# Cross-attention and routed experts, one core: the last batch's routing in two passes, the setup products and first key sums moved

## The chip, the cores and the metric

One core of one Trainium2 chip runs the whole program in one launch. The metric is the device time of one execution in microseconds (us), lower is better. TensorE is called PE here, VectorE DVE, ScalarE ACT, GpSimd POOL, and SyncE, whose queue issues most transfers, SP.

## What is computed

For each of 16 batches, 512 token rows of width 256 attend to 1,601 context rows, then go through an expert layer with 8 experts:

```python
x = x + attention(layernorm(x), ctx, ctx, mask)      # Q = xn@Wq+bq, K = ctx@Wk+bk, V = ctx@Wv+bv,
                                                     # softmax(mask(Q@K^T)/16) @ V, layer norm, gamma, beta
xt = layernorm(x).reshape(8192, 256)
gates = softmax(xt @ wg); e = argmax(gates)          # one expert for each row
pos = running count of rows of the same expert       # over all rows, in order
keep = pos < 1024; slot = e*1024 + min(pos, 1023)
disp[slot] += xt * keep
h = relu(disp @ w1[e] + b1[e]); eo = h @ w2[e] + b2[e]
x = x + eo[slot] * (gate * keep)
```

Everything is float32. The kernel splits each matrix operand into a high and a low part and multiplies three times (high by high, high by low, low by high).

## The kernel before, in words

**Attention.** `attention()` works in steps of one tile (128 token rows), four tiles to a batch, `t` from FIRST_STEP = -4 to LAST_STEP = NT + QT = 68. Every engine runs its own `step(at)` in order, and semaphores tie the engines together. In step `t`, PE multiplies the scores of tile `t` (L930 to L932 through `score_chunk`, four chunks), transposes the probabilities of tile `t-1` (L984, `probs_turn`) and multiplies them with the context (`attend`), and finishes tile `t-2` (`attn_turn`, `value_product`) and tile `t-3` (`xn2` transposes L1089, router logits L1097). Once in a batch it also turns the next batch's normalised tokens (L1011, `xn_turn`, quarter `r == 1`) and multiplies them by Wq times Wk transposed (`qk_product`, `r == 2`). All results except scores and attention output go through three PSUM banks, `turn[0..2]`, handed out in rotation in the order of the list TURNS, which `turn_groups(t)` writes out. PE takes a bank once the group three places earlier has been read.

**What ACT, DVE and POOL do.** ACT copies each turned result as the high part (L511), makes the mask (L543, `mask_prep`), exponentiates (L605), rounds the context to its high part (`ctxT_high` L517, `ctx_high` L526 and L528 in three parts), normalises the next batch's tokens (L553, `tokens_norm`) and sums the key bias products (L561, `kb_sums`). DVE subtracts for the low parts (L655, L657, L703), masks scores and takes their row maximum (L780, one custom instruction), subtracts the key bias from it (L773 makes it for a batch, L790 applies it), and does statistics and routing. POOL makes the reciprocal square roots as powers (L443, L450, L465), multiplies tokens by the key bias (L474), makes the context's low parts (`low_part`, L434 and L437) and issues the scatters (L488).

**Setup.** Weights arrive in `probs`. PE turns Wq and Wk (L940), ACT copies them into the space of `mask_in` (L639), PE multiplies them (L946), and then makes all bias products: L952 for the query bias, L954 for one constant, L956 for the key bias row. Then come the first tokens' transposes (L1011). Because `mask_in` holds the turned weights, SP issues the first mask only when the bias products are done (L362, after the wait of `t == -1`). In step -1 DVE takes the statistics of the second batch's tokens (`token_stats` L680, `token_moments` L688 and L691, POOL L443, `token_shift` L696), and ACT sums the first batch's key products.

**Routing.** `router(at, part)` and `places(at)` on DVE run once per batch, in quarter 3 of the step three tiles behind: row maximum, one-hot choice, a product on PE with a triangular matrix that counts (L1079 to L1083), then slot numbers (L878) and the gate (L882). POOL then writes each tile's rows (256 values, mean, reciprocal deviation, gate, token number) to `slots` in DRAM with one indirect transfer for each tile (L488): for most batches two in quarter 0, one in quarter 1, one in quarter 2 (SCATTERED); for the last batch all four in step 68.

**Experts.** `experts()` loads rows of 512 slots (L1198), normalises them (L1338), transposes (L1380), splits (L1259, L1303) and multiplies with w1 and w2 (L1348 to L1350, outputs `hps` and `acc`) in 128 units. The low parts of the first expert's w1 and w2 are made by POOL after its last attention step (L499, L501). Their high parts are made by ACT in step 64 (L586, L589). The first unit waits for both halves of the rows' low part (`x_lo`).

## Time and profile before

| What | Value |
|---|---|
| Time, median of 3 runs | 1293.47 us (1292.24 to 1295.87) |
| The profiled execution's own time | 1294.21 us |
| Its span, first to last instruction | 1292.4 us |
| PE busy | 1235.4 us, 96% of the span |
| DVE busy | 978.5 us, 76% |
| ACT busy | 758.2 us, 59% |
| POOL busy | 564.5 us, 44% |
| DMA, mean over the span | 141 GB/s |

The page counts an engine as busy while it computes. Its chain of waits starts at the last instruction and follows back to what released each one. Where PE is busy without a break, the rest of the kernel does not set the time there. The places to look at are those where PE is idle or runs its matmuls at a lower clock.

### The profile page before, as it was taken

The page shows a single profiled execution, that of the slowest core. Times are in us where ns is not written, and L with a number is a line of the kernel's source. Part 1 is how long each engine was busy: PE and PEld are TensorE (multiplying, and loading weights), DVE is VectorE, ACT ScalarE, POOL GpSimd, SP SyncE. Part 2 cuts the span into 40 slices and gives each one's busy share as a digit, 9 for nine tenths or more (in the row PEclk, how much of TensorE's full clock was granted, in tenths as well). Part 3 has the DMA queues.
Part 4 walks back from the last instruction along what each step waited for, and adds up shares of the span by engine and source line. Part 5 has one row for each costly group of instructions (what it writes and reads, how often), then busy time and mean ns, then how long its engine had stood idle before and what let it go on. Part 6 is the DMA issues. An engine that isn't in the chain of part 4 may idle for free.

```text
span 1292.4 us, 23725 instructions
## 1 busy us (share of the span) xinstructions
PE 1235.4 (96%) x8625; PEld 1166.0 (90%) x8625; DVE 978.5 (76%) x2376; ACT 758.2 (59%) x1431; POOL 564.5 (44%) x548
## 2 busy tenths in 40 slices
PE   6899999999999999999999999992999999999997
PEld 5899999999999999999999999992899999999996
DVE  4678887888878887888778887864687687777774
ACT  5677776777777676777777776660234334334331
POOL 3243445444544435444453445426064255345342
PEclk9899999999999999999999999995899999999999
DMA  6967635436345364462644525422231231231200
GB/s 200 297 206 233 222 109 196 174 130 215 129 168 198 102 232 144 142 219 78 225 151 156 200 98 184 139 88 93 70 114 51 93 115 65 83 127 66 74 30 13
DMA packets 96964, 181.93 MB, mean 141 GB/s; under 512 B 8880, under 2 KB 76822, under 8 KB 96720
## 3 DMA queue, kind: packets, MB, share of 16 engines
q1 hardware_dynamic: 90704, 166.31, 38.3%
q0 software_dynamic: 6144, 14.09, 2.9%
q8 instruction: 70, 1.15, 0.4%
q14 instruction: 46, 0.38, 0.1%
HBM read 149.38 MB, written 33.82 MB: 142 GB/s over the span
## 4 chain that ended last, share of the span: by engine, by line
PE 79%; ACT 10%; DVE 6%; issue 2%; DMA 1%; POOL 1%; SPq 0%; POOLq 0%; DVEq 0%; ACTq 0%
PE scores L930 7%; PE turn L984 7%; PE scores L932 6%; PE scores L931 6%; PE hps L1348 5%; PE acc L1348 5%; PE hps L1349 5%; PE hps L1350 5%; PE acc L1349 5%; PE acc L1350 5%; PE outp L932 4%; PE outp L930 4%; PE outp L931 4%; ACT probs L605 4%; PE turn L1097 2%
## 5 line engine op out<-in xcount | busy, mean ns | idle before, releaser
L930 PE MATMUL outp<-ctx_hi,probsT_hi 128*128 128x256 f32 (+1 forms) x832 | 240.4, 289 | 0.0
L932 PE MATMUL outp<-ctx_hi,probsT_lo 128*128 128x256 f32 (+1 forms) x832 | 233.2, 280 | 0.0
L931 PE MATMUL outp<-ctx_lo,probsT_hi 128*128 128x256 f32 (+1 forms) x832 | 232.7, 280 | 0.0
L1262 ACT ACTIVATE hid_hi<-hid 128x512 fp32r<-128x512 f32 x128 | 81.0, 633 | 237.2 <-DVE hid L1310 237.2
L930 PE MATMUL scores<-ctxT_hi,qkT_hi 128*128 128x402 f32 x512 | 199.1, 389 | 6.9 <-DVE rowmax L780 5.3
L655 DVE TENSOR_TENSOR probsT_lo<-turn,probsT_hi 128x512 fp32r<-128x512 f32 (+1 forms) x256 | 149.8, 585 | 45.9 <-ACT probsT_hi L511 43.3
L931 PE MATMUL scores<-ctxT_lo,qkT_hi 128*128 128x402 f32 x512 | 177.9, 347 | 0.0
L932 PE MATMUL scores<-ctxT_hi,qkT_lo 128*128 128x402 f32 x512 | 177.9, 347 | 0.0
L511 ACT ACTIVATE probsT_hi<-turn 128x512 fp32r<-128x512 f32 (+1 forms) x256 | 131.4, 514 | 70.3 <-PE turn L984 61.1
L1310 DVE TENSOR_SCALAR hid<-hps,room 128x512 f32<-128x512 f32 x128 | 95.7, 748 | 86.3 <-PE hps L1350 85.8
L930 PEld LDWEIGHTS outp<-ctx_hi,probsT_hi 128*128 128x128 f32 (+1 forms) x832 | 156.8, 188 | 0.7
L931 PEld LDWEIGHTS outp<-ctx_lo,probsT_hi 128*128 128x128 f32 (+1 forms) x832 | 156.7, 188 | 0.7
L932 PEld LDWEIGHTS outp<-ctx_hi,probsT_lo 128*128 128x128 f32 (+1 forms) x832 | 156.1, 188 | 0.0
L450 POOL TENSOR_TENSOR row<-ve,halves 128x1 f32<-128x1 f32 x64 | 35.9, 561 | 263.0 <-DVE ve L766 262.9
L1348 PE MATMUL acc<-ctx_hi,hid_hi 128*128 128x256 f32 x512 | 146.8, 287 | 1.0 <-DVE hid_lo L1315 0.9
L1349 PE MATMUL acc<-ctx_lo,hid_hi 128*128 128x256 f32 x512 | 144.1, 281 | 0.0
L1350 PE MATMUL acc<-ctx_hi,hid_lo 128*128 128x256 f32 x512 | 143.5, 280 | 0.0
L605 ACT ACTIVATE probs<-probs,negmax 128x1608 f32<-128x1608 f32 x64 | 104.9, 1639 | 48.2 <-DVE negmax L790 48.2
L984 PE MATMUL turn<-ident,probs 128*128 128x128 f32 (+1 forms) x832 | 132.8, 273 | 0.3 <-DVE probsT_lo L655 0.3
L465 POOL TENSOR_TENSOR rstd<-ve,halves 128x1 f32<-128x1 f32 x64 | 46.2, 722 | 177.4 <-DVE ve L810 177.4
L543 ACT ACTIVATE mask_neg<-mask_in,masked 128x804 bf16<-128x804 uint32 (+1 forms) x128 | 122.3, 956 | 0.0
L434 POOL TENSOR_TENSOR ctx_lo<-ctx_lo_raw,ctx_hi 128x768 fp32r<-128x768 f32 (+2 forms) x48 | 114.9, 2395 | 3.9 <-ACT ctx_hi L526 3.4
(160 smaller groups left out, 3322.3 us busy)
## 6 DMA issues: line engine op xcount, KB each, us to landing
mask_in<-in_mask_BxSxS_ik SPq DMA_DIRECT2D x64, 800.5 KB, 4.4
ctxT_lo_raw<-in_ctx_1024T SPq DMA_DIRECT2D x32, 804.0 KB, 7.1
room<-in_L_ffn_w SPq DMA_DIRECT2D x16, 1024.0 KB, 5.6
ctx_lo_raw<-in_ctx SPq DMA_DIRECT2D x16, 640.0 KB, 7.4
slots<-blank SPq DMA_DIRECT2D x8, 1040.0 KB, 9.7
rows<-slots SPq DMA_DIRECT2D x16, 520.0 KB, 3.4
room<-in_x SPq DMA_DIRECT2D x16, 512.0 KB, 9.5
ctx_lo_raw<-in_ctx SPq DMA_DIRECT2D x16, 512.0 KB
```

Source lines behind the costliest of these rows:

```text
L434: last = g.tensor_tensor(out=ctx_lo[par][:, j0:full, :], in0=ctx_raw[par][:, j0:full, :], in1=ctx_hi[par][:, j0:full, :].bitcast(F32), op= ...
L511: a.activation(out, in_, kw.pop("func", ACT.Copy), **kw).then_inc(S["turn_evac"], 1)
L543: made = a.activation(mask_neg[:, k0:k1], mask_in[:, k0:k1].bitcast(U32), ACT.Relu, bias=masked[:], scale=-MASKED)
L605: a.activation(probs[:], probs[:], ACT.Exp, bias=negmax[:, t % 2:t % 2 + 1], accum_out=rowsum[:, t % 2:t % 2 + 1]).then_inc(S["exp_done"], 1)
L655: ins = TT(out=out, in0=psum, in1=hi.bitcast(F32), op=ALU.subtract)
L930: mm(out, w_hi, m_hi, start=first, stop=False)
L931: mm(out, w_hi, m_lo, start=False, stop=False)
L932: return mm(out, w_lo, m_hi, start=False, stop=last)
L984: last = nc.tensor.transpose(bank[0:n, o:o + P], probs[:, j * P:j * P + n], ident[:])
L1348: mm(out, w_hi, m_hi, start=first, stop=False)
L1349: mm(out, w_hi, m_lo, start=False, stop=False)
L1350: return mm(out, w_lo, m_hi, start=False, stop=last)
```

## The change

1. **First step.** The turned Wq and Wk go to the space of the two `row` buffers and no longer to `mask_in`, so SP no longer waits before the first mask. The query bias product becomes a group of its own (`qbias`) in step -3, after both token transposes. The key bias products (`biases`) move to step -2, after the second query product. ACT's high part of Wv moves behind the second query copy of step -2, and POOL's low part of it to step -3's place. DVE waits for it (`wv_lo_set`) before it masks the first scores.
2. **First key sums.** The first batch's key sums move on ACT from step -1 to step 0, behind the masks. The key bias of the first batch (`key_bias`) moves on DVE behind the first masking instruction. The second batch's token statistics move from step -1 to step 0, behind the first row maximum's negation, POOL's power with them, and ACT's `tokens_norm` behind the first exponential.
3. **Last batch.** Routing runs twice for batch 15: in step 66 (EARLY_STEP) with the first three tiles, whose rows are scattered then, and in step 67 with all four, after which only the fourth tile is scattered in step 68. In step 66 the counting product comes between the `xn2` transposes and the logits. In both passes the gate is made ahead of the counts. Batch 14's four scatters all go to step 64.
4. **First expert's low parts.** w1's is made by DVE at the end of step 64, w2's by DVE after its last step, once all scatters have landed.
5. **Experts.** In the first unit of each group PE waits for the rows' low part half by half.

```diff
+EARLY_STEP = NT + 2
+def router_pass(t):
+    if t == EARLY_STEP:
+        return NB
+    if t % QT == 3 and batch_ok(t // QT - 1):
+        return t // QT + (t > EARLY_STEP)
+    return 0
...
-SETUP_TURNS = [("setup", 0, 0), ("setup", 0, 1), ("product", 0, 0), ("biases", 0, 0)]
+SETUP_TURNS = [("setup", 0, 0), ("setup", 0, 1), ("product", 0, 0)]
...
+        wq_t, wk_t = (row[n][:].rearrange("p i w -> p (i w)")[:, 0:KT * D].rearrange("p (k n) -> p k n", k=KT)
+                      for n in range(2))
...
-                    if t == -1:
-                        sp.wait_ge(S["turn_full"], TURN_NO[("biases", 0, 0)] + 1)
...
-                if t == FIRST_STEP:
+                if t in (FIRST_STEP, 0):
                     token_rstd(at, 1)
-                if t == FIRST_STEP:
+                if t == FIRST_STEP + 1:
                     pool.wait_ge(S["wv_hi_set"], 1)
...
+                    if b == NB:
+                        scatter(k, range(QT) if r == 0 else ())
+                    elif b < NB:
+                        scatter(k, SCATTERED[r])
+                if t in (EARLY_STEP, LAST_STEP):
+                    early = t == EARLY_STEP
+                    pool.wait_ge(S["token_set"], NB)
+                    pool.wait_ge(S["slot_ready"], NB if early else NB + 1)
+                    pool.wait_ge(S["gate_done"], NB if early else NB + 1)
+                    scatter((NB - 1) % 2, range(QT - 1) if early else (QT - 1,))
...
             ATTENTION.run(pool, step)
-            pool.wait_ge(W["w1_hi_set"], HB)
-            g.tensor_tensor(out=w1_lo, in0=w1_in, in1=w1_hi.bitcast(F32), op=ALU.subtract).then_inc(W["w1_lo_set"], HB)
-            pool.wait_ge(W["w2_hi_set"], HB)
-            g.tensor_tensor(out=w2_lo, in0=w2_in, in1=w2_hi.bitcast(F32), op=ALU.subtract).then_inc(W["w2_lo_set"], HB)
...
                     ctx_high((b + 1) % 2, 1, at.count(lambda t: t // QT + 2))
-                    kb_sums(at, 0, 2)
+                    if b >= 0:
+                        kb_sums(b + 1, 0, 2)
+                if t == 0:
+                    kb_sums(0, 0, QT)
...
-                if batch_ok(b + 1) and r == 0 and t > FIRST_STEP:
+                if batch_ok(b + 1) and r == 0 and t > 0:
                     tokens_norm(at)
...
+                if t == FIRST_STEP + 2:
+                    act.wait_ge(S["weights_in"], 32)
+                    a.activation(wv_hi[:], wv[:], ACT.Copy).then_inc(S["wv_hi_set"], 1)
...
+                if t == 0:
+                    tokens_norm(at)
...
+                if t == 0:
+                    dve.wait_ge(S["wv_lo_set"], 1)
                 if tile_ok(t):
...
+                    if t == 0:
+                        key_bias(at)
...
+                if t == 0:
+                    for i in range(QT):
+                        token_stats(at, i, 1)
+                    token_moments(at, 1)
+                    token_shift(at, 1)
                 if tile_ok(t - 3):
                     normalise(at)
+                if t == EARLY_STEP:
+                    for part in (3, 4):
+                        router(at, part)
...
+                if t == NT:
+                    dve.wait_ge(W["w1_hi_set"], HB)
+                    TT(out=w1_lo, in0=w1_in, in1=w1_hi.bitcast(F32), op=ALU.subtract).then_inc(W["w1_lo_set"], HB)
...
             ATTENTION.run(dve, step)
+            dve.wait_ge(W["w2_hi_set"], HB)
+            dve.wait_ge(scatter_done[(NB - 1) % 2], 16 * NT // 2)
+            TT(out=w2_lo, in0=w2_in, in1=w2_hi.bitcast(F32), op=ALU.subtract).then_inc(W["w2_lo_set"], HB)
...
                 if batch_ok(b + 1) and r == 1:
                     xn_turn(at, 1)
+                if t == FIRST_STEP + 1:
+                    qbias_product(at)
...
                 if batch_ok(b + 1) and r == 2:
                     qk_product(at, 1)
+                if t == FIRST_STEP + 2:
+                    kbias_product(at)
...
                     last.then_inc(S["turn_full"], 1)
+                if t == EARLY_STEP:
+                    places_product(at)
                 if tile_ok(t - 1):
                     attend(at, 10, JT)
...
-                    if hb == 0:
-                        pe.wait_ge(S["x_lo"], at.count(lambda n: KT * (n // HB + 1)))
...
                     for k in range(KT):
+                        if hb == 0:
+                            pe.wait_ge(S["x_lo"], at.count(lambda n: KT * (n // HB) + k + 1))
```

## Rows read from the trace of the kernel before

**Rows 1.** Busy by stretch: PE, PEld, DVE, ACT, POOL (us), granted clock, DMA share, GB/s.

```profile
50.00:64.00 14.00, 14.00 (x97) 13.30 (x96) 10.52 (x18) 10.41 (x16) 4.62 (x3) 1.00 0.99 306
```

**Rows 2.** The chain of waits at the start: start us, us, what.

```profile
13.30 1.50 PE turn L952 x8
...
15.66 1.92 PE turn L956 x4
```

**Rows 3.** Instructions in order of time, start of the kernel: start us, us, engine, line.

```profile
20.69 0.79 PE L930 MATMUL turn<-xnT_hi,mqk_hi 128*128 128x512 f32 x1 [1.41 <-DVE xnT_lo L655]
27.02 0.45 PE L930 MATMUL scores<-ctxT_hi,qkT_hi 128*128 128x402 f32 x1 [1.56 <-DVE qkT_lo L657]
28.84 1.81 ACT L543 ACTIVATE mask_neg<-mask_in,masked 128x804 bf16<-128x804 uint32 x2
29.96 5.22 POOL L434 TENSOR_TENSOR ctx_lo<-ctx_lo_raw,ctx_hi 128x1280 fp32r<-128x1280 f32 x2
30.03 2.87 DVE L696 SCALAR_TENSOR_TENSOR shiftx<-mvx,rstdx 128x4 f32<-128x4 f32 x1 [1.13 <-POOL rstdx L443]
32.82 2.39 DVE L773 TENSOR_SCALAR kb<-kb_sum,bqk 128x4 f32<-128x4 f32 x1
32.94 2.07 ACT L553 ACTIVATE room<-room,shiftx,rstdx 128x256 f32<-128x256 f32 x4 [1.03 <-DVE shiftx L696]
35.13 1.82 DVE L780 CUSTOM_DVE_ANT_0 probs<-scores,mask_neg 128x1608 f32<-128x1608 f32 x1
37.01 0.70 PE L930 MATMUL scores<-ctxT_hi,qkT_hi 128*128 128x402 f32 x1 [5.30 <-DVE rowmax L780]
37.31 1.64 ACT L605 ACTIVATE probs<-probs,negmax 128x1608 f32<-128x1608 f32 x1 [2.30 <-DVE negmax L790]
...
40.28 0.60 ACT L511 ACTIVATE probsT_hi<-turn 128x512 fp32r<-128x512 f32 x1 [1.24 <-PE turn L984]
...
45.36 0.26 ACT L511 ACTIVATE probsT_hi<-turn 65x128 fp32r<-65x128 f32 x1
```

**Rows 4.** The same view later: the same key bias instruction of another batch.

```profile
189.91 0.22 DVE L773 TENSOR_SCALAR kb<-kb_sum,bqk 128x4 f32<-128x4 f32 x1
```

**Rows 5.** The same view around the last scatters and the first expert rows.

```profile
874.38 1.04 POOL L488 DMA_INDIRECT slots<-row,slot  x1 [0.18 <-issue]
...
876.91 0.42 DVE L655 TENSOR_TENSOR attnT_lo<-turn,attnT_hi 128x256 fp32r<-128x256 f32 x1 [3.12 <-ACT attnT_hi L511]
...
878.75 0.56 POOL L450 TENSOR_TENSOR row<-ve,halves 128x1 f32<-128x1 f32 x1 [2.05 <-DVE ve L766]
...
889.75 0.18 DVE L882 RECIPROCAL row<-gsum 128x4 f32<-128x4 f32 x1
...
890.85 0.97 POOL L488 DMA_INDIRECT slots<-row,slot  x1 [5.68 <-DVE row L882]
...
900.11 4.50 POOL L501 TENSOR_TENSOR ctx_lo<-room,ctx_hi 128x2048 fp32r<-128x2048 f32 x1
...
908.54 0.79 PE L1348 MATMUL hps<-xT_hi,ctxT_hi 128*128 128x512 f32 x1 [1.41 <-DVE xT_lo L1303]
...
919.02 1.38 DVE L1338 TENSOR_SCALAR xn<-rows 128x256 f32<-128x256 f32 x4
```

**Rows 6.** The chain of waits into the experts: start us, us, what.

```profile
894.67 2.21 DMA slots<-row,slot
...
897.14 3.23 DMA rows<-slots
...
900.47 4.32 DVE xn L1338
```

**Rows 7.** Instructions in order of time at 208 and 219 us: POOL beside DVE.

```profile
207.92 1.04 POOL L488 DMA_INDIRECT slots<-row,slot  x1 [0.18 <-issue]
...
208.02 1.00 DVE L703 TENSOR_TENSOR ctxT_lo<-ctxT_lo_raw,ctxT_hi 128x804 fp32r<-128x804 f32 x1 [0.69 <-ACT ctxT_hi L517]
...
219.11 1.83 DVE L703 TENSOR_TENSOR ctxT_lo<-ctxT_lo_raw,ctxT_hi 128x1608 fp32r<-128x1608 f32 x1
```

More of the change, by code:

```diff
@@ L443, in token_rstd, with scatter @@
                 g.tensor_tensor(out=rstdx[:], in0=vex[:], in1=halves[:], op=ALU.pow).then_inc(S["rstdx"], 1)
+            def scatter(k, tiles):
+                for i in tiles:
+                    g.indirect_dma_start(
+                        out=slots, out_offset=bass.IndirectOffsetOnAxis(ap=slot[k][:, i:i + 1], axis=0),
+                        in_=row[k][:, i, :], in_offset=None, bounds_check=TOKENS - 1, oob_is_err=False) \
+                        .then_inc(scatter_done[k], 16)
             def step(at):
@@ L877, in places @@
-                dve.wait_ge(S["part_set"], at.count(nbatch))
-                TT(out=slot[k][:], in0=slotf[:], in1=over[:], op=ALU.add).then_inc(S["slot_ready"], 1)
-                dve.wait_ge(S["gates_done"], at.count(nbatch))
-                v.tensor_reduce(gsum[:], gates[:], AX.X, ALU.add).then_inc(S["gsum_set"], 1)
-                dve.wait_ge(S["gsum_set"], at.count(nbatch))
-                v.reciprocal(row[k][:, :, D + 2], gsum[:]).then_inc(S["gate_done"], 1)
+                if not last:
+                    if at.batch - 1 > 0:
+                        dve.wait_ge(S["token_next"], n - 1)
+                    v.tensor_copy(row[k][:, :, D + 3], token[:]).then_inc(S["token_set"], 1)
+                    dve.wait_ge(S["added_set"], n)
+                    TT(out=count[:], in0=count[:], in1=added[:], op=ALU.add).then_inc(S["count_set"], 1)
@@ new lines, in places @@
+                dve.wait_ge(S["place_set"], n)
+                if not last:
+                    TS(base[:], pick[:], -float(CAP), float(EXPERTS * CAP), ALU.mult, ALU.add).then_inc(S["base_set"], 1)
+                TS(over[:], place[:], float(CAP), NOWHERE, ALU.is_ge, ALU.mult).then_inc(S["over_set"], 1)
+                if not last:
+                    dve.wait_ge(S["token_set"], n)
+                    v.tensor_scalar_add(token[:], token[:], float(SQ)).then_inc(S["token_next"], 1)
+                    dve.wait_ge(S["count_set"], n + 1)
+                    v.tensor_copy(countb[:], count[:]).then_inc(S["countb_set"], 1)
@@ L884, in _ @@
+                dve.wait_ge(S["base_set"], n)
+                TT(out=slotf[:], in0=base[:], in1=place[:], op=ALU.add).then_inc(S["part_set"], 1)
+                dve.wait_ge(S["over_set"], n)
+                dve.wait_ge(S["part_set"], n)
+                TT(out=slot[k][:, i0:i1], in0=slotf[:, i0:i1], in1=over[:, i0:i1], op=ALU.add).then_inc(S["slot_ready"], 1)
+                if not last:
+                    gate(at, i0, i1)
             dve.wait_ge(S["consts"], 10)
@@ L1036, in qk_product, with places_product @@
                 last.then_inc(S["turn_full"], 1)
+            def places_product(at):
+                b, n = at.batch, router_pass(at.t)
+                pe.wait_ge(S["onehot_done"], n)
+                if b - 1 > 0:
+                    pe.wait_ge(S["countb_set"], b - 1)
+                bank = turn_bank(at, ("places", b - 1, 1 if n > NB else 0), at.t, QT)
+                flat = lambda a: a.rearrange("p i e -> p (i e)")
+                region = bank[:, 0:QT * EXPERTS]
+                mm(region, tri[:], flat(onehot[:]), start=True, stop=False)
+                for back in range(1, QT):
+                    mm(region[:, back * EXPERTS:], ones[:], flat(onehot[:, 0:QT - back, :]),
+                       start=False, stop=False)
+                mm(region, ones[:], countb[:].unsqueeze(1).broadcast_to([P, QT, EXPERTS]), start=False, stop=True) \
+                    .then_inc(S["turn_full"], 1)
             def attn_turn(at):
```

180 lines of the change are left out of this document (98 added, 82 removed).

## The prediction

> **What bounds the kernel now.** I first read the share of busy time by stretch: from 50 us on PE is busy without a break, 14.00 of 14.00 us [rows 1], and nothing that other engines do sets the time there. So only the start and the passage into the experts can give anything. I then read the chain of waits in those two places, and the instructions in order of time for the causes. At the start, the bias products stand between Wq times Wk and the token turns, from 13.30 to 17.58 us [rows 2]. Later PE waits 5.30 us for the first row maximum, and its next score matmul takes 0.70 us against 0.45 us ten us earlier, so the lower of its two clock levels (1.2 against 2.4 GHz) holds after that pause [rows 3]. The masking could have started when the scores ended, at 37.01 - 5.30 = 31.71 us, but starts at 35.13. DVE is held by two tiny instructions: L696 took 2.87 us for 4 columns, and L773 took 2.39 us, where it takes 0.22 us elsewhere [rows 3, 4]. Each ends when one of POOL's two large subtractions (5.22 us together, from 29.96) ends: a POOL subtraction that starts first holds such a DVE instruction until it is over. At the other end the last rows are scattered one by one, 890.85 to 894.67, then 3.23 us of loading, then the first normalisation of expert rows takes 4.32 us where four take 1.38 us elsewhere, held by POOL's low part of w2, which starts just before at 900.11 and runs 4.50 us [rows 5, 6].
>
> **Start, step by step.** Times are those of the profiled execution. The token turns start at 13.30 in place of 17.58. The query bias product (1.50) now stands behind them, while ACT and DVE split the tokens; that split ended 1.41 us after the last turn before [rows 3], so it ends at 16.4 and the product at 16.7: the first query product starts near 16.8, 3.9 us earlier than 20.69. Scores followed it by 6.33 us [rows 3] and do again: 23.1. The key bias products (15.66 + 1.92 - 14.80 = 2.8 us at the clock they had) now stand in PE's idle 1.56 us before the scores [rows 3]. At the clock of the row at 27.02 they take half, 1.4, and are hidden; at the lower clock they cost 1.2 more. I take hidden, as the row after them shows the higher level. Scores end at 31.71 - 3.9 = 27.8. The masks ended at 30.65 and get the Wv copy (no more than the 0.60 of a 512 column copy) ahead of them, so at the latest 30.65 - 3.9 + 0.6 = 27.4. SP no longer waits ahead of the first mask, so its transfer isn't later than before, and its data was there when ACT asked. Masking therefore runs from 27.8 to 29.7.
>
> Now the moved pieces. POOL has the low part of Wv (half of 1024 columns), the key product (1024 columns) and the context's low parts in its queue. At the rate of the row at 29.96, 5.22 us for 2304 columns, these are 1.2, 2.3, 1.7 (768 columns) and 2.9 (1280 columns) us. The Wv copy on ACT ends near 22.9 behind the second query copy, so POOL is done with these at 24.2, 26.6, 28.4 and 31.3. ACT's four sums are ready well before 31.3. DVE reaches the key bias at 29.7, inside POOL's last piece, and is held to 31.3, as L773 was. Row maximum less bias, then the exponential starts at 31.7 in place of 37.31: 5.6 earlier. Behind it come the second batch's statistics (about 2 us on DVE), POOL's power (1.13 [rows 3]), so 34.8; and there POOL goes straight into its third piece (1024 columns, 2.4 us), with L696 waiting beside it to 37.2. ACT's `tokens_norm`, 2.07 us, now waits for that **ahead of the first probability copy**, which so starts at 39.3 against 40.28: only 1.0 of the 5.6 us is left there. What comes back: PE has by then done all four score chunks of step 1 and three turns, so ACT's four copies (3 x 0.60 + 0.26) and the masks (1.81) go back to back and end at 43.1 against 45.62, 2.5 earlier [rows 3]. PE's own work was spread behind these copies and half of it at the lower clock, and by its own chain it gains about 3.7. Both limits meet in step 2; I take 3.4. The removed waits and the moved DVE copies of the biases cost nothing, since they lie beside PE's query products; without that cover they would be 0.6.
>
> **End, step by step.** Batch 14's four scatters in step 64 hold POOL from 874.38 for 4 x 1.27 us (1.27 = (894.67 - 890.85)/3 [rows 5, 6]) to 879.46, and behind them the power at 878.75 that the tail waits for: **+0.7**. w1's low part on DVE: 2048 columns at 1.83 us for 1608 [rows 7] is 2.3, in a pause of 3.12 us ahead of 876.91 [rows 5]. It has no row for this size, so between 1.83 and POOL's 4.50: I take 2.3 and cost it at nothing; at 4.50 it costs 1.4. It runs beside the scatters. At 208 us a scatter took 1.04 us beside a DVE subtraction of two SBUF inputs of 1.00 us [rows 7], no more than the others, so nothing is added. The Trainium skill (SBUF — State Buffer, "Who interferes with whom") says that DVE in a mode which uses both its ports keeps POOL from writing descriptors until it ends, and that a subtraction of two SBUF inputs contends only with POOL's reads; if these subtractions kept scatters back as its two-port modes do, the tail would be some 2 us later and the sum that much smaller. By its rule for subtractions, the trace agrees.
>
> The early pass (eleven small DVE instructions of about 0.2, some in the pause for POOL's power, and a PE product of 0.3 beside ACT's copy) has its slots near 887.2 by my count. POOL starts 0.9 after the gate (890.85 - 889.93 [rows 5]), so at 888.1, and its fourth scatter, due by its own slots at 890.9, waits for the three before it: 888.1 + 3 x 1.27 = 891.9 against 894.67: **-2.7**, the 0.7 included. Bounds: -3.8 when only its own slots count, -1.4 when the early pass is 1.4 late. The rows are then loaded 2.7 earlier, and w2's low part (2.3) lies on DVE inside their 3.23 us. The held normalisation falls from 4.32 to 0.4: **-3.9**. PE then starts its first unit after one half of the low part in place of both, a copy and a subtraction less: **-0.9**. The first unit starts at 908.54 - 7.5 = 901.0.
>
> **Sum.** -3.4 - 2.7 - 3.9 - 0.9 = -10.9 on a span of 1292.4. The profiled execution took 1294.21, 0.74 over the median of 1293.47; the change is subtracted from the median: **1282.6 us**.
>
> **Rivals.**
> (a) *The start gains more*: POOL's pieces happen to fall so that L773 and L696 aren't held. Then the exponential starts at 30.1 and the normalisation is over 2.4 us sooner; the start gives 5.5 to 7. For it: each race is decided by tenths of us. Against it: both lost before. 1279.5. Chance 0.15.
> (b) *The start gives almost nothing*: `tokens_norm` ahead of the probability copies, with PE's patchy work leaving it at the lower clock through step 1 (after 5.30 us of idling its matmul took 0.70 [rows 3]; there are pauses of 2.0, 2.7 and 2.4 in my schedule). Half speed over some 3 us costs 1.7 to 2, a norm that is later still takes the rest. 1285. Chance 0.22.
> (c) *The end gives less*: w1's low part overruns its pause, or w2's isn't over when the rows land and the normalisation waits again: 2 to 3 us back. 1285. Chance 0.12.
> (d) *Slower*: the bias groups' new places turn the rotation of the three banks by one for every step. If a bank's own position mattered (a write beside another engine's read), PE would lose in each of 64 steps; from 10.9/64 = 0.17 us a step the change is slower, at 0.25 it gives 1298. Against it: each group still follows the same group three places earlier, and PE has no idle time there [rows 1]. Chance 0.03.
> (e) *The change doesn't do what it says*: the scatters are bound by landing, not by issue, and the fourth lands as late as before: only 3.9 + 0.9 + 3.4 stay, 1285.5. Chance 0.05.
>
> **How the numbers follow.** The forecast has 0.43. Its own terms reach from -14 to -7.5. With (a), (b), (c) and (e) the range is 1277.5 to 1287.0. I take 0.3%, 3.9 us, as what a measurement can tell: only (d), or several losses at once, come to within that. Faster 0.94, same 0.04, slower 0.02.
>
> **What would show it.** In the changed kernel's rows: L1011 starting near 13.3; scores near 23.1; L773 taking over 1 us after the masking and L696 over 2 us; ACT's L553 ahead of the first L511 of step 1, near 39; PE without break from about 47; four L488 in a row at 874 less 3.4; the last L488 some 6 us before today's time in all; no L1338 over 0.5 us; the first L1348 at 897.6. A PE pause in steps 2 to 63, or an L1338 that is held, would prove it wrong.

## The result and the profile after

On one chip, run in turn with the kernel before, the changed kernel takes **1285.71 us** (median of 5, 1283.66 to 1285.86) against 1295.87 (median of 5, 1292.24 to 1298.45): ratio 0.9921, 95% interval 0.9900 to 0.9942, so some 10.2 us or 0.8% less. The forecast was 1282.6 with a range of 1277.5 to 1287.0; it took 10.9 us off 1293.47, the median of the first three times of before. The profiled execution has a span of 1283.9 us, 8.5 less than the 1292.4 of before, and an own time of 1285.71 against 1294.21.

The start of the changed kernel, instructions in order of time; these answer to [rows 3] and [rows 4]:

```profile
16.31 0.50 PE L1019 MATMUL turn<-xnT_hi,mqk_hi 128*128 128x512 f32 x1 [0.20 <-DVE xnT_lo L692]
...
21.73 0.45 PE L1019 MATMUL scores<-ctxT_hi,qkT_hi 128*128 128x402 f32 x1 [1.05 <-DVE qkT_lo L694]
...
23.47 1.82 ACT L570 ACTIVATE mask_neg<-mask_in,masked 128x804 bf16<-128x804 uint32 x2 [1.41 <-DMA mask_in<-in_mask_BxSxS_ik]
24.61 4.71 POOL L453 TENSOR_TENSOR ctx_lo<-ctx_lo_raw,ctx_hi 128x768 fp32r<-128x768 f32 x2
26.70 1.83 DVE L831 CUSTOM_DVE_ANT_0 probs<-scores,mask_neg 128x1608 f32<-128x1608 f32 x1 [4.63 <-PE scores L1021]
28.46 0.89 DVE L746 TENSOR_SCALAR kb<-kb_sum,bqk 128x4 f32<-128x4 f32 x1
29.26 0.53 PE L1019 MATMUL scores<-ctxT_hi,qkT_hi 128*128 128x402 f32 x1
29.64 1.64 ACT L635 ACTIVATE probs<-probs,negmax 128x1608 f32<-128x1608 f32 x1 [1.50 <-DVE negmax L842]
32.61 2.38 POOL L453 TENSOR_TENSOR ctx_lo<-ctx_lo_raw,ctx_hi 128x1024 fp32r<-128x1024 f32 x1
32.68 2.32 DVE L733 SCALAR_TENSOR_TENSOR shiftx<-mvx,rstdx 128x4 f32<-128x4 f32 x1 [1.14 <-POOL rstdx L462]
35.03 2.08 ACT L580 ACTIVATE room<-room,shiftx,rstdx 128x256 f32<-128x256 f32 x4 [3.67 <-DVE shiftx L733]
36.15 0.35 PE L1019 MATMUL scores<-ctxT_hi,qkT_hi 128*128 128x402 f32 x1
37.02 1.06 ACT L538 ACTIVATE probsT_hi<-turn 128x512 fp32r<-128x512 f32 x2
```

Scores start 5.3 us earlier than in [rows 3]. The key bias (L746) is still held, 0.89 us against 0.22 in [rows 4], until POOL's subtraction ends near 29.3. `shiftx` (L733) starts 0.07 behind a POOL subtraction, and both end at 35.0. ACT's norm (L580) waits for it, and the probability copies wait for the norm. PE's scores of step 1 are at the lower clock level from 29.26 to 36 (0.53 to 0.54 us each, then 0.35; the granted clock is 0.52 between 29 and 36 us).

The routing tail of the changed kernel in the same view, answering to [rows 5]:

```profile
868.29 2.29 DVE L898 TENSOR_TENSOR ctxT_lo<-room,ctxT_hi 128x2048 fp32r<-128x2048 f32 x1
868.96 2.53 POOL L466 DMA_INDIRECT slots<-row,slot  x1 [0.18 <-issue]
...
874.35 0.97 POOL L466 DMA_INDIRECT slots<-row,slot  x1 [0.30 <-issue]
875.34 0.58 POOL L476 TENSOR_TENSOR row<-ve,halves 128x1 f32<-128x1 f32 x1
...
882.75 0.16 DVE L971 TENSOR_TENSOR slot<-slotf,over 128x3 uint32<-128x3 f32 x1
883.76 1.04 POOL L466 DMA_INDIRECT slots<-row,slot  x1 [3.23 <-DVE slot L971]
...
885.87 0.16 DVE L971 TENSOR_TENSOR slot<-slotf,over 128x1 uint32<-128x1 f32 x1
...
887.66 0.97 POOL L466 DMA_INDIRECT slots<-row,slot  x1 [0.30 <-issue]
```

The early pass has three slots at 882.75, and the last slot is there at 885.87, long before POOL's fourth scatter at 887.66. The first of batch 14's scatters, at 868.96, took 2.53 us where the others here take 0.97 to 1.04.

The chain of waits of the changed kernel into the experts, answering to [rows 6] (start us, us, what):

```profile
887.66 2.21 DMA slots<-row,slot
890.13 3.30 DMA rows<-slots
893.53 0.42 DVE xn L1446
...
896.94 0.77 PE hps L1456
```

Transfers cost what they cost before; the normalisation is 0.42 us in place of 4.32.

Busy time by stretch of the changed kernel (columns as in [rows 1]); the second stretch is the start of the first expert unit:

```profile
50.00:64.00 14.00, 14.00 (x96) 13.29 (x96) 10.23 (x20) 9.51 (x15) 6.12 (x3) 1.00 0.79 219
896.90:903.00 6.10, 6.06 (x14) 4.81 (x15) 2.00 (x3) 0.65 (x2) 0.00 (x0) 0.50 0.91 334
```

PE is without a break at 50 us, as in [rows 1]. In the first expert unit it is busy too, but at the lower level: 6.2 us of it here, 3.4 in the profile of before.

**Where the 8.5 us are**, each piece a difference of starts in the two profiles:

| piece | before | after | moved | forecast |
|---|---|---|---|---|
| first scatter of batch 14 in step 64 | 874.38 | 868.96 | -5.4 | -3.4 |
| from there to the last row's power (L450, L476) | 4.37 | 6.38 | +2.0 | +0.7 |
| from there to the fourth scatter | 15.92 | 12.32 | -3.6 | -3.4 |
| from there to the first expert product | 13.87 | 9.28 | -4.6 | -4.8 |
| from there to the end | 383.9 | 387.0 | +3.1 | 0 |

The experts gave 3.1 us back. Some 0.9 of it is lost at once: the lead is 11.6 us at the first expert product and 10.7 from the next unit on, with the longer stay at the lower level. It then falls to 9.6 and, later, to 8.5. Both falls lie at rows like these, the changed kernel in order of time:

```profile
934.04 0.73 POOL L1342 TENSOR_TENSOR ctx_lo<-room,ctx_hi 128x256 fp32r<-128x256 f32 x1
934.07 1.25 DVE L1423 TENSOR_TENSOR hid_lo<-hid,hid_hi 128x512 fp32r<-128x512 f32 x1
...
937.45 3.55 DVE L1437 SCALAR_TENSOR_TENSOR base<-b_all,rows 128x256 f32<-128x256 f32 x2
...
937.48 0.76 POOL L1337 TENSOR_TENSOR ctxT_lo<-room,ctxT_hi 128x256 fp32r<-128x256 f32 x1
...
939.57 0.74 POOL L1342 TENSOR_TENSOR ctx_lo<-room,ctx_hi 128x256 fp32r<-128x256 f32 x1
```

The same two base sums over all groups of that kernel (ns: minimum, median, maximum):

```profile
L1437 DVE SCALAR_TENSOR_TENSOR base<-b_all,rows x64: 469/478/3164, 911.2 to 1266.1; 128x256 f32<-128x256 f32 x64
```

One sum of two SBUF inputs takes 0.48 us as a rule. Here POOL started four subtractions back to back 0.03 us later (the first and the last are shown), and the sum took 3.16 us, ending 0.3 us behind the last of them. I call a base sum of over 1 us a hold. Another is at 1125.01. The profile of before has none: at these places, seven in the experts, where POOL makes the next expert's low parts beside the base sums, its longest sum takes 0.97 us.

What a hold costs can be read from PE. From the first `hps` product of a group of eight units to that of the next it is 23.31 us in both profiles, but for the first group (22.54 before, 23.40 after). The two groups at a hold of the change take 24.08 and 23.66, so 1.1 us more together, and before has no such pair. With 0.9 for the first group, two holds make up the 3.1.

### The profile page after: what moved, and what is told of

Read it like the earlier page. It is cut to its first block, busy times and chain, and to the rows that moved or that the text cites. A ratio compares the mean times of both kernels' runs of the same rounds, so it can differ in the third digit from the quotient of the medians.

```text
span 1283.9 us, 23752 instructions
## 1 busy us (share of the span) xinstructions
PE 1235.8 (96%) x8630; PEld 1164.8 (91%) x8630; DVE 982.0 (76%) x2387; ACT 757.7 (59%) x1432; POOL 555.0 (43%) x546
## 4 chain that ended last, share of the span: by engine, by line
PE 74%; ACT 11%; DVE 8%; issue 3%; POOL 2%; DMA 1%; SPq 0%; POOLq 0%; DVEq 0%; ACTq 0%
PE scores L1019 7%; PE turn L1082 6%; PE scores L1021 6%; PE scores L1020 6%; PE acc L1456 4%; PE hps L1456 4%; PE hps L1457 4%; PE hps L1458 4%; PE acc L1457 4%; PE acc L1458 4%; PE outp L1021 4%; PE outp L1019 4%; PE outp L1020 4%; ACT probs L635 4%; ACT room L580 2%
## 5 line engine op out<-in xcount | busy, mean ns | idle before, releaser
L476 POOL TENSOR_TENSOR row<-ve,halves 128x1 f32<-128x1 f32 x64 | 36.0, 562 | 261.6 <-DVE ve L812 261.6
L831 DVE CUSTOM_DVE_ANT_0 probs<-scores,mask_neg 128x1608 f32<-128x1608 f32 x64 | 116.4, 1819 | 4.8 <-PE scores L1021 4.6
## 6 DMA issues: line engine op xcount, KB each, us to landing
slots<-blank SPq DMA_DIRECT2D x8, 1040.0 KB, 10.7
```

The lines of the kernel that those rows point to most:

```text
L831: v.tensor_tensor_reduce(out=probs[:].rearrange("p (c w) -> p c w", c=NC), in0=scores[:, :, 0:CW], in1=mask_neg[:].rearrange("p (c w) -> p ...
```

## The experiments

Ratios are to the kernel before, timed in turn on the same chip; its medians for the three groups of kernels were 1296.01 (a to d), 1296.23 (r_before, r_after, n and w) and 1296.95 (e, m, y and x). Starts of events, in us, are from each kernel's profile. Holds are base sums of over 1 us; behind a plus sign, `token_of` casts (L1433) of over 1 us.

| kernel | first scores | masking, step 1 | batch 14's first scatter | first expert product | from there to the end | holds |
|---|---|---|---|---|---|---|
| before | 27.02 | 45.86 | 874.38 | 908.54 | 383.9 | 0 |
| r_before | 23.97 | 42.36 | 870.89 | 904.89 | 386.2 | 2 |
| after | 21.73 | 40.66 | 868.96 | 896.94 | 387.0 | 2 |
| r_after | 21.87 | 40.79 | 869.82 | 897.73 | 388.2 | 3 |
| a_bias_front | 23.51 | 43.27 | 871.25 | 899.12 | 386.4 | 1 |
| b_keys_front | 21.87 | 43.23 | 872.28 | 900.15 | 386.0 | 1 |
| n_shift_first | 21.93 | 39.03 | 868.80 | 896.74 | 388.3 | 3 |
| c_low_on_pool | 21.18 | 40.11 | 868.00 | 898.27 | 385.9 | 1 |
| d_scatter_spread | 21.91 | 40.82 | 868.91 | 894.71 | 386.6 | 2 |
| e_one_pass | 21.62 | 40.53 | 868.39 | 899.36 | 387.5 | 2 |
| w_warm | 21.54 | 40.45 | 869.70 | 897.63 | 387.8 | 3 |
| m_base_later | 21.82 | 40.72 | 869.70 | 897.58 | 394.9 | 5 + 2 |
| y_no_warm | 21.84 | 38.88 | 868.09 | 893.89 | 394.8 | 4 + 3 |
| x_with_warm | 20.91 | 38.97 | 867.91 | 893.78 | 395.5 | 5 + 2 |

### The start undone in parts: a_bias_front, b_keys_front

The first puts the query and key bias products back ahead of the token turns, DVE's copies of them with them:

```diff
+                if t == FIRST_STEP + 1:
+                    qbias_product(at)
+                    kbias_product(at)
                 if batch_ok(b + 1) and r == 1:
                     xn_turn(at, 0)
...
-                if t == FIRST_STEP + 1:
-                    qbias_product(at)
...
-                if t == FIRST_STEP + 2:
-                    kbias_product(at)
```

> The changed kernel, but with both groups of bias products back ahead of the first token turns (the mask is still not held back, the key sums stay moved). In the changed kernel's profile the first scores start at 21.73, step 2 at 44.76, the span is 1283.9. Theory 1, the place of the bias products carries most of the start, partly through the clock (the query products ran at the higher level from their first matmul): first scores 26 to 27, query products with 0.63 us matmuls again, step 2 near 48 to 49, span 3 to 4.5 longer. Rival, the key sums and statistics carry it, as masking in the changed kernel waits little beyond the scores and the token norm is ahead of the first probability copy: step 2 within 1 us of 44.76.

The second puts the first key sums, the key bias, the second batch's token statistics and its norm back to step -1:

```diff
-                if t in (FIRST_STEP, 0):
+                if t == FIRST_STEP:
                     token_rstd(at, 1)
...
-                    if b >= 0:
-                        kb_sums(b + 1, 0, 2)
-                if t == 0:
-                    kb_sums(0, 0, QT)
+                    kb_sums(b + 1, 0, 2)
...
-                if t == 0:
-                    tokens_norm(at)
...
-                    if t == 0:
-                        key_bias(at)
```

> The changed kernel, but with the first batch's key sums, its key bias and the second batch's statistics back in their old places ahead of the first masking. Theory 1, as the bias products carry most of the start: step 2 starts 1 to 2 us later than 44.76, as the power, L733 and L746 are again held by POOL ahead of the masking while the token norm no longer stands between exponential and probability copy. Rival, that the moved key sums carry the start: step 2 3 us later or more, near 48 or 49. If the held instructions cost nothing there, step 2 is where it was.

Measured: a_bias_front 0.9949 (0.9932 to 0.9966), b_keys_front 0.9955 (0.9943 to 0.9967). Those times alone don't part them from the full change; the profiles do. Without the bias move scores start 1.8 us later and step 1's masking 2.6; step 2, where the expectation was stated, is 2.6 late, less than the 3.2 to 4.2 I expected and more than the rival's 1; at step 64 it is 2.3 (1.4 against r_after). Without the key sums' move the first masking is held back to 32.65. The rows of b_keys_front, in order of time:

```profile
27.60 2.83 DVE L728 SCALAR_TENSOR_TENSOR shiftx<-mvx,rstdx 128x4 f32<-128x4 f32 x1 [2.79 <-POOL rstdx L462]
30.35 2.38 DVE L741 TENSOR_SCALAR kb<-kb_sum,bqk 128x4 f32<-128x4 f32 x1
32.65 1.82 DVE L826 CUSTOM_DVE_ANT_0 probs<-scores,mask_neg 128x1608 f32<-128x1608 f32 x1
```

Both tiny instructions are held as in [rows 3], and the masking comes 5.95 us later than in the full change. By step 1's masking 2.6 is left of it, as the norm no longer stands ahead of the probability copies. At step 2 it is 3.3 (3.2 against r_after), where I had expected 1 to 2: the rival, 3 or more, is what came out, and the moved key sums carry no less of the start than the bias products do. At step 64 it is 3.3 (2.5 against r_after).

### What the hold of `shiftx` costs: n_shift_first

POOL waits for `shiftx` before its third piece, so nothing of POOL runs beside it:

```diff
+                if t == 0:
+                    pool.wait_ge(S["shift_set"], 2)
                 if batch_ok(b) and r == 0:
                     low_part(b % 2, 2, at.count(lambda t: len(PARTS) * (t // QT + 1)))
```

> The changed kernel with one wait more: in step 0 POOL starts the third part of the context's low half (2.4 us) only when DVE has done the token shift L733. Theory, POOL's subtraction holds L733 and with it the token norm, which stands ahead of the first probability copy: L733 falls from 2.33 to 0.2 us, norm and first copy come 2.1 us earlier, step 2 starts 1.5 to 2.1 us earlier (44.76 before) and the span is as much shorter. Rival, L733 is slow for itself, or what it gives is taken by the next wait: step 2 within 0.5 us.

The rows of n_shift_first:

```profile
32.85 0.16 DVE L735 SCALAR_TENSOR_TENSOR shiftx<-mvx,rstdx 128x4 f32<-128x4 f32 x1 [1.13 <-POOL rstdx L462]
...
33.09 2.36 POOL L453 TENSOR_TENSOR ctx_lo<-ctx_lo_raw,ctx_hi 128x1024 fp32r<-128x1024 f32 x1 [0.28 <-DVE shiftx L735]
...
273.99 0.48 DVE L784 SCALAR_TENSOR_TENSOR row<-scaled,rstd,xres 128x256 f32<-128x256 f32 x1 [1.37 <-DMA slots<-row,slot]
```

2.32 us becomes 0.16: POOL's subtraction was what held it. Step 1's masking is 1.6 us earlier than in the profile after. Step 2 is 0.9 us earlier, less than the 1.5 to 2.1 I expected: the chain of waits no longer runs through the norm but through PE's own scores of step 1, at the lower clock level until 35.6. At step 64 0.2 us is left against the first profile of the change (868.80 against 868.96) and 1.0 against r_after (869.82). The difference lies in one place: at 273.99 DVE waited 1.37 us for a scatter to land, which took 0.8 of the lead. r_after has the same wait (1.32 us) and loses the same 0.8 there; the first profile of the change has not. So it is not an effect of this edit. Ratio 0.9902 (0.9878 to 0.9927), not apart from the change.

### The end undone in parts: c_low_on_pool, d_scatter_spread, e_one_pass

c_low_on_pool gives both low parts back to POOL, behind its last step:

```diff
-                if t == NT:
-                    dve.wait_ge(W["w1_hi_set"], HB)
-                    TT(out=w1_lo, in0=w1_in, in1=w1_hi.bitcast(F32), op=ALU.subtract).then_inc(W["w1_lo_set"], HB)
...
             ATTENTION.run(pool, step)
+            pool.wait_ge(W["w1_hi_set"], HB)
+            g.tensor_tensor(out=w1_lo, in0=w1_in, in1=w1_hi.bitcast(F32), op=ALU.subtract).then_inc(W["w1_lo_set"], HB)
```

> The changed kernel, but with both low parts of the first expert's weights made by POOL after its last scatter, as before. Theory, a DVE or POOL instruction that starts first holds the other: the first scatter of step 64 takes 1.0 in place of 2.53 us and the tail is 1.3 to 1.5 us earlier, but the first normalisation of expert rows is held by POOL again, 3 to 4.3 us: the first expert unit starts 2 to 3 us later than in the changed kernel relative to step 64. Rival, the long scatter is not caused by the subtraction on DVE (a queue of descriptors, say): the first scatter still takes 2.5 us and the first unit starts 4 us later.

Its rows, in order of time:

```profile
868.00 1.04 POOL L466 DMA_INDIRECT slots<-row,slot  x1 [0.18 <-issue]
...
872.88 0.58 POOL L476 TENSOR_TENSOR row<-ve,halves 128x1 f32<-128x1 f32 x1
...
890.61 4.50 POOL L532 TENSOR_TENSOR ctx_lo<-room,ctx_hi 128x2048 fp32r<-128x2048 f32 x1
890.96 5.29 DVE L1444 TENSOR_SCALAR xn<-rows 128x256 f32<-128x256 f32 x4 [7.26 <-DMA rows<-slots]
```

The step-64 scatter is down from 2.53 to 1.04 us: it was DVE's subtraction of w1's low part that held it. With four scatters in a row but no hold, the power comes 4.88 us after the first of them, against 4.37 before the change and 6.38 in it. The price of the low parts on POOL shows at the end, where POOL's 4.50 us piece holds the normalisations: four take 5.29 us, the first of them 4.33 in the chain of waits, as before the change. So from the step-64 scatter to the first expert product it is 30.27 against 27.98, 2.3 us more, inside what was expected. Ratio 0.9939 (0.9923 to 0.9956).

d_scatter_spread puts batch 14's four scatters back to their old steps:

```diff
-                    if b == NB:
-                        scatter(k, range(QT) if r == 0 else ())
-                    elif b < NB:
+                    if b <= NB:
                         scatter(k, SCATTERED[r])
```

> The changed kernel, but with batch 14's scatters spread again over steps 64, 65 and 66 (two, one, one). Theory, the four scatters in a row, the first held by the subtraction on DVE, keep the power of step 65 waiting (876.03 - 873.3, some 2 us later than it need be): the power comes 2 us earlier, the last scatter and the first expert unit too, 1 to 2 us. Rival, the scatters in steps 65 and 66 stand in the early pass's way instead and the last scatter lands as now: 0 to 0.5 us.

Its rows, in order of time:

```profile
868.91 2.53 POOL L466 DMA_INDIRECT slots<-row,slot  x1 [0.18 <-issue]
...
873.27 0.56 POOL L476 TENSOR_TENSOR row<-ve,halves 128x1 f32<-128x1 f32 x1 [0.56 <-DVE ve L810]
...
885.50 0.97 POOL L466 DMA_INDIRECT slots<-row,slot  x1 [0.30 <-issue]
```

The power runs at 873.27 in place of 875.34, and the fourth scatter and the first expert product are each 2.2 us earlier than in the change. Ratio 0.9915 (0.9888 to 0.9941): four scatters in one step are a loss inside the change, though one that the time of the whole doesn't resolve. The hold is still there, and costs the power nothing here: it comes 4.36 us after the first scatter, as before the change.

e_one_pass routes batch 15 once, in step 67:

```diff
-EARLY_STEP = NT + 2
+EARLY_STEP = 10 ** 6
...
-                    scatter((NB - 1) % 2, range(QT - 1) if early else (QT - 1,))
+                    scatter((NB - 1) % 2, range(QT))
```

> The changed kernel with one routing pass for the last batch (in step 67, all four tiles), and its four scatters after it. Theory, as the last scatter waits for its three forerunners in POOL's queue, and the first of these starts 0.85 after the slots are ready: the slots come at about 886 as in the changed kernel, the scatters start at 886.9 and the fourth at 890.7 in place of 887.66, the first expert unit 3 us later relative to step 64. Rival, the rows' landing sets the time and not POOL's issue: 0 to 1 us later.

From the step-64 scatter to the first expert product it is 30.97 us against 27.98: the two passes are worth 3.0. The scatters run from 886.23 to 890.12. Ratio 0.9928 (0.9913 to 0.9944).

### The same kernels again: r_before, r_after

> The kernel before, profiled once more. In its first profile the query products began at the lower clock level (0.63 us for a matmul of 512 columns) and reached the higher one at 24.3 us, first scores at 27.02. Theory, the moment at which the clock rises in the setup differs from one execution to the next: here it may rise before 20.7, with matmuls of 0.40 us from the first and first scores at 25 to 25.5. Rival, the moment belongs to the program: 0.63 us until about 24.3 again.

> The changed kernel, profiled and timed once more. Its first profile had the higher clock level in the query products from their first matmul, first scores at 21.73, the first expert unit 6.2 us at the lower level, and two holds of L1437 of 3.2 us (at 937 and 1125). Theory, clock moments differ by execution while the holds belong to the program: the holds are at the same two groups, the time at the lower level is another (3 to 6 us), ratio to before 0.990 to 0.994. Rival, the holds are chance too: none or others.

The kernel before, run again, has an own time of 1292.99 (one execution); r_after has 0.9926 (0.9903 to 0.9948). The start of r_before, PE in order of time:

```profile
13.13 1.16 PE L952 MATMUL turn<-bq,mask_in 128*128 128x1 f32 x8
...
18.32 0.50 PE L930 MATMUL turn<-xnT_hi,mqk_hi 128*128 128x512 f32 x1 [1.73 <-DVE xnT_lo L655]
...
23.97 0.70 PE L930 MATMUL scores<-ctxT_hi,qkT_hi 128*128 128x402 f32 x1 [2.58 <-DVE qkT_lo L657]
24.48 0.54 PE L931 MATMUL scores<-ctxT_lo,qkT_hi 128*128 128x402 f32 x1
...
27.38 0.34 PE L931 MATMUL scores<-ctxT_lo,qkT_hi 128*128 128x402 f32 x1
```

Same code, another clock: its first query product takes 0.50 us where [rows 3] has 0.79, and those behind it 0.40 where the first profile has 0.63 up to 24 us. (I read the level from these durations: the column of the granted clock says 1.00 for both stretches.) So scores come 3.05 us earlier; then the scores are at the lower level, 0.54 at a granted clock of 0.50, until 27.2, where those of the change take 0.34 to 0.35. So what the start is worth depends on which execution of before it is held against: at the step-64 scatter 5.4 us against the first, 1.9 against r_before (1.1 with r_after). Part of the spread comes later: r_after's 0.8 at 275 us, told above. At step 12, ahead of that, the two profiles of the change lead the first of before by 5.8 and 5.7 us, and r_before by 2.3 and 2.2. The forecast's 3.4 lies between.

r_before also has two holds of its base sums. So they are not the change's, and they move: 944.35 and 1178.70 in r_before, 937.45 and 1125.01 in the change, 938, 986 and 1174 in r_after. I had expected r_after to repeat the places of the first profile; it didn't.

### The base sums one unit later: m_base_later

```diff
-                if group_ok(grp) and hb in (4, 5):
+                if group_ok(grp) and hb in (5, 6):
```

> The changed kernel with the expert groups' base sums (L1437, two inputs in SBUF) one unit later, at units 5 and 6 of a group in place of 4 and 5. Theory, POOL works off its subtractions one behind the other after the output scatters of units 2 and 3, and DVE's base sum falls between them and is held 3.2 us, one to three times a run, 1.1 us of the span each: a unit later POOL's backlog is gone, no L1437 is held for over 1 us, and the part from the first unit to the end is 1 to 3 us shorter (387.0 and 388.2 in the two profiles of the changed kernel). Rival, the hold only moves to another DVE instruction (L1418, L1423 or L1411) or PE did not wait for it: the part is as long as before.

The first pair of them in m_base_later, and the instruction held at the next such place, in order of time:

```profile
937.78 3.90 DVE L1437 SCALAR_TENSOR_TENSOR base<-b_all,rows 128x256 f32<-128x256 f32 x2
...
985.65 3.15 DVE L1433 CAST token_of<-rows 128x4 uint32<-128x4 f32 x1
```

The opposite came out: 394.9 us from the first expert product to the end against 387.0. Five base sums are held (3.5 us), and at the other two of the seven places the cast `token_of` (L1433), which moved with them, takes 3.15 us in place of 0.16. So all seven places have a hold. Ratio 0.9975 (0.9961 to 0.9990). My idea that POOL's backlog would be gone by then fell. The other direction, a unit earlier, wasn't run. The seven make up nearly all of the 7.9: the two groups at each of them take some 48.0 us together against 46.6 without a hold, so 1.4 each, 9.7 in all, where the change's two holds cost 2.2; the end behind the last group's start is 0.7 longer.

### PE kept busy ahead of the experts: w_warm, y_no_warm, x_with_warm

w_warm adds 44 products without use while the last rows are on their way:

```diff
+            pe.wait_ge(S["w1_lo_set"], HB)
+            for n in range(WARM):
+                mm(acc[ST - 1][:, 0:D], w1_hi[:, 0, 0:P], w1_hi[:, 0, 0:D], start=True, stop=True)
             pe.wait_ge(S["b1_set"], 1)
```

> The changed kernel with 44 matmuls of 256 columns on PE between the last routing product and the first expert rows; they write an accumulator bank that the first unit overwrites and change no output. Theory, the first expert unit runs at the lower clock level because PE was idle for 9 us ahead of it, which costs half of 4 to 6 us: with PE busy there the first unit's matmuls take 0.40 us from the start, and the span is 2 to 3 us shorter. Rival, DVE or the two holds of L1437 set the time of the first units: the matmuls are faster but the span is the same within 0.5. If the 44 matmuls are too long (at the lower level all along they take 10.3 us) the first unit is later by 1 to 2.

PE of w_warm in order of time:

```profile
886.00 7.75 PE L1466 MATMUL acc<-ctxT_hi 128*128 128x256 f32 x44
894.92 1.64 PE L1492 MATMUL xps<-ident,xn 128*128 128x128 f32 x8 [1.17 <-DVE xn L1447]
897.63 0.55 PE L1457 MATMUL hps<-xT_hi,ctxT_hi 128*128 128x512 f32 x1 [1.07 <-DVE xT_lo L1412]
897.98 0.63 PE L1458 MATMUL hps<-xT_lo,ctxT_hi 128*128 128x512 f32 x1
...
901.35 0.40 PE L1457 MATMUL hps<-xT_hi,ctxT_hi 128*128 128x512 f32 x1
```

The first unit starts faster, 0.55, falls back to 0.63 and rises at 901.2, after 3.7 us in place of 6.2. The pause for the rows, 1.17 and 1.07 us with little between, still came ahead of the fall. I had expected the higher level from the first product on, and a span 2 to 3 us shorter; the span is 0.5 below r_after's. Its ratio is 0.9897 (0.9879 to 0.9915), which overlaps r_after's on the same chip. In the profiles of the change and of its variants without the products the stay at the lower level is 4.2 to 6.2 us, but in those of before 3.4 and 3.0: that the products are the cause isn't shown.

y_no_warm puts m_base_later, d_scatter_spread and n_shift_first together, and x_with_warm adds the 44 products:

> Three edits together on the changed kernel: batch 14's scatters spread over three steps, POOL's third part of step 0 behind the token shift, base sums one unit later. If their terms add: 2.2 (tail), 1.0 (start), 1 to 3 (holds), so 4 to 6 us below the changed kernel, a ratio to before of 0.987 to 0.990. Rival, the later base sums cost what they save: 3 us or less below it.

> The same three edits and the 44 matmuls that keep PE busy ahead of the first expert unit. In w_warm the clock had risen by then but the first unit fell back to the lower level after 0.3 us for 3.2 us. Theory, the pauses for the rows' high and low parts bring the level down again, so it gives 1 us at most: 0 to 1 us below y_no_warm. Rival, it gives 2 us or more, as its median against the changed kernel in the same call suggested (1283.08 against 1287.36).

They took 0.9949 (0.9936 to 0.9963) and 0.9938 (0.9924 to 0.9953). Start and end add up: y_no_warm has its first expert product at 893.89, 3.0 us ahead of the change. Its experts take 394.8, as in m_base_later, again with a hold at all seven places, and that eats it: I had expected a ratio of 0.987 to 0.990. The 44 products gave 0.45 us between the medians (1290.74 against 1291.19), inside the 0 to 1 I expected and not the rival's 2; the intervals overlap. d_scatter_spread and n_shift_first together without the later base sums weren't run.

## Why the prediction came out as it did

The measured median lies inside the range, 3.1 us above the forecast. The mechanisms at both ends held. But a hold at step 64, the fourth scatter and the experts missed, and the start's size was luck: it came out 2 us larger in the first pair of profiles and smaller against r_before. That the sum comes as near as it does is in part these misses cancelling.

**Start, -3.4: the mechanism right, the size open.** For "PE without break from about 47", the start of step 2, the chain of waits has 44.76; PE's last pause ended at 39.06. The order is as forecast: key bias held, `shiftx` held, the norm ahead of the probability copies; POOL's pieces took 1.29, 2.42 and 4.71 us against 1.2, 2.3 and 4.6. But "scores followed it by 6.33 us and do again" took the clock of one execution for the kernel's: at the higher level scores followed the first query product by 5.42 in the change and 5.65 in r_before, against 6.33. The Wv copy was also done at 20.9 and not 22.9, as ACT was ahead for the same reason, so the exponential is at 29.64 (31.7 said), the first probability copy at 37.02 (39.3). Also wrong, at no cost: the masks' data was not there when ACT asked, it waited 1.41 us, and the masks still ended before the scores. The start is worth 5.4, or 1.9 to 1.1, by the execution of before. Rivals (a) and (b), more or almost nothing, each come near one of them. (a)'s mechanism didn't happen: the tiny instructions were held. (b)'s did in part: step 1's scores ran at the lower level from 29.26 to 36. In the change the wait for the norm hid this; in n_shift_first, where that wait is shorter, these scores are what the chain of waits runs through.

**Step 64, "so nothing is added": wrong.** Ahead of the power 2.0 us are lost and not 0.7. Four scatters in a row alone cost 0.5 (c_low_on_pool), near the forecast; the other 1.5 is the hold, which the prediction put at nothing. I took the row at 208 us, where POOL's scatter had started 0.10 us before DVE's subtraction [rows 7], as proof that the two don't meet. In step 64 DVE was first, by 0.67 us, and the scatter lasted until 0.9 us after DVE's 2.29 us were over. c_low_on_pool settles it: no subtraction, 1.04 us.

The trace of before already had the order that matters, in a row that I passed over when I wrote "no more than the others":

```profile
881.86 0.48 DVE L739 SCALAR_TENSOR_TENSOR row<-scaled,rstd,xres 128x256 f32<-128x256 f32 x1 [0.44 <-POOL rstd L465]
...
882.01 1.25 POOL L488 DMA_INDIRECT slots<-row,slot  x1 [0.18 <-issue]
```

DVE started 0.15 us first, and the scatter took 1.25 us. The change has one more such pair away from its two ends: a scatter at 414.27 took 1.83 us beside a subtraction that had started 0.08 before it. The fourteen profiles have 27 scatters to `slots` that started while such a DVE instruction, with two inputs in SBUF, was running (these three and their like): each ended some 0.92 us after DVE's did, little less than the 0.97 to 1.04 that a scatter takes elsewhere here. The Trainium skill (SBUF — State Buffer, "Who interferes with whom") puts the blocking of descriptor writing on DVE's two-port modes, and has a subtraction of two SBUF inputs contend with POOL instructions that read SBUF. I took the scatter for one that only writes. By that reading it would have taken 1.04 us here, and it took 2.53 in every profile in which DVE's subtraction came first, so the measurement decides against the reading; whether it is a read of the scatter, which names `slot` as an input, that waits is not shown. The same section says that the order of issue decides who blocks; with that these rows agree. My sentence "by its rule for subtractions, the trace agrees" rested on a row in which the order of starts was the other.

**The fourth scatter, -2.7 with the 0.7 included: 1.1 too much.** From the power to it 3.6 us are saved (3.4 said), but the power lost 2.0, so -1.6 is left beyond the start. e_one_pass prices the two passes at 3.0, and d_scatter_spread the four scatters in one step, hold included, at 2.2. The limit is as forecast: the fourth scatter has its slot at 885.87 and waits for three others.

**Normalisation and half-by-half wait, -3.9 and -0.9:** 4.6 against 4.8, with the normalisation at 0.42. Undone, 2.3 us and not 3.9 came back: from the fourth scatter to the first expert product 3.8 more (13.10 against 9.28), and 1.5 less ahead of it, without DVE beside the scatters (17.17 against 18.70).

**What stood in no step: the experts.** The sum let them take what they took. They took 3.1 us more: 0.9 of it at the lower clock level in the first unit, the rest at two held base sums. Across the runs with the base sums where the change has them, the stretch is 383.9 with no hold, 385.9 to 386.4 with one, 386.2 to 387.5 with two, 387.8 to 388.3 with three. No run took the holds away, but the groups show their price inside one execution: 23.31 us each without a hold, 1.1 us more for two groups with one. Whether a hold comes is decided some 3 us ahead of it, where POOL and DVE start a subtraction each within 0.03 us of one another (934.04 and 934.07 above). These eleven profiles have 77 such places. In 17 DVE's subtraction was the one held (1.25 or 1.26 us, 0.68 elsewhere), and each of the 17 is followed by a hold of the base sum. Of the other 60 three are. What decides a race of 0.03 us, and so why one execution has no hold and another three, stays open.

Rival (c) said 2 to 3 us back at the end, for other reasons. (d) didn't come: PE has no pause at 50 us. (e) didn't either: the fourth scatter is 7.0 earlier.

## What to carry to other kernels

Who starts first decides between DVE and POOL: a row in which one doesn't hold the other tells nothing of the reverse order, so look at which of the two starts first before costing an overlap at nothing (where the starts are 0.03 us apart, either can be held), for POOL's DMA issues as for its arithmetic. When a small work is moved beside a large one of the other engine, check the tiny instructions behind it, whose 0.2 us can become 2. Count the held instructions of every kind: where the base sums moved, the cast beside them was held in their place. And take the start of a kernel from more than one execution before forecasting by its clock: here the same code differed there by 3 us.

## What the runs showed that I had not expected

DVE's subtraction of two SBUF inputs held POOL's scatter: 2.53 us beside it, 1.04 without it (c_low_on_pool), and 1.04 where the scatter came first [rows 7]. In all 27 such pairs of the fourteen profiles the scatter ended some 0.92 us after DVE's instruction.

The reverse: a base sum of 0.48 us that started 0.03 us before four POOL subtractions back to back took 3.16 and outlasted them all. So a hold isn't over with the first instruction of POOL, and a lead of 0.03 us in the trace doesn't tell which of the two is held.

The higher clock level is reached at different moments of the same program: in r_before the eight small bias products at 13.13 took 1.16 us and in the first profile of before 1.71, and its first query product at 18.32 took 0.50 us, while in the first profile of before that product took 0.79 [rows 3]. In the first expert unit the lower level lasted some 3 to 6.2 us.
